# Routed blocks of a mixture-of-experts layer: a new order of the steps inside each round

### What is the reference?

```python
x = x + attention(layernorm(x))
xf = layernorm(x).reshape(-1, 1024)                 # 2048 tokens per core
logits = xf @ gate_w.T                              # 16 experts
_, topk_idx = top_k(logits + expert_bias, 2)        # 2 experts per token
topk_w = normalised sigmoid(logits) of the two
for e in range(16):                                 # inner width 512
    h = silu(xf @ w1[e].T + b1[e]) * (xf @ w3[e].T + b3[e])
    y = y + gatew[:, e:e+1] * (h @ w2[e].T + b2[e])
hs = silu(xf @ sw1.T + sb1) * (xf @ sw3.T + sb3)    # shared expert, width 1024
x = x + y + hs @ sw2.T + sb2
```

### Which lines change?

Round s now holds: the transposes of the rows of block s+1, W1 of block s, W3 of block s, the second layer of block s-2, and the transposes of the inner rows of block s-1. There is one more round, and the orders of ScalarE and VectorE follow. GpSimd issues the W2 gather of block s+1 in round s, behind the second layer of block s-2; before, it issued that of block s+2 in round s, behind the second layer of block s-1. Buffers, their number, and the work are the same.

```diff
--- before.py
+++ after.py
@@ -480,9 +480,9 @@
             if s + LANES < NBLK:
                 e.wait_ge(*pe.of("bh", s, 1))
                 gather_hidden(s + LANES)
-            if 1 <= s and s - 1 + LANES < NBLK:
-                e.wait_ge(*pe.of("by", s - 1))
-                gather_output(s - 1 + LANES)
+            if 2 <= s and s - 2 + LANES < NBLK:
+                e.wait_ge(*pe.of("by", s - 2))
+                gather_output(s - 2 + LANES)
             if s == NBLK - 3:
                 e.wait_ge(*pe.of("bh", s, 1))
                 e.dma_start(out=pieces(SW2), in_=pieces(W["sw2"])).then_inc(landed("sw2"), 16)
@@ -844,23 +844,20 @@
         block_transpose(0)
         e.wait_ge(*dve.of("shm", 31))
         e.wait_ge(*dve.of("b13", 1))
-        for s in range(NBLK + 1):
+        for s in range(NBLK + 2):
+            if s + 1 < NBLK:
+                block_transpose(s + 1)
+            elif s < NBLK + 1:
+                turn_gates(0 if s < NBLK else 2)
             if s < NBLK:
                 block_hidden(s, 0)
-            if s >= 1:
-                hidden_transpose(s - 1)
-            if s < NBLK:
-                if s + 1 < NBLK:
-                    block_transpose(s + 1)
-                else:
-                    turn_gates(0)
                 block_hidden(s, 1)
-            else:
-                turn_gates(2)
             if s == NBLK - 1:
                 turn_gates(1)
-            if s >= 1:
-                block_out(s - 1)
+            if s >= 2:
+                block_out(s - 2)
+            if 1 <= s <= NBLK:
+                hidden_transpose(s - 1)
         turn_gates(3)
 
         e.wait_ge(landed("sw2"), 16)
@@ -1060,20 +1057,20 @@
 
         xt_evict(0)
         e.wait_ge(*dve.of("b13", 1))
-        for s in range(NBLK):
-            e.wait_ge(*pe.of("bh", s, 0))
-            if s >= 1:
-                e.wait_ge(*dve.of("hm", s - 1))
-            e.activation(bsil, hidden_bank(s, 0)[:, :], AF.Silu).then_inc(*act.tick("bsi", s))
-            if s >= 1:
-                ht_evict(s - 1)
+        for s in range(NBLK + 1):
             if s + 1 < NBLK:
                 xt_evict(s + 1)
             else:
-                gates_evict(0)
-        gates_evict(1)
-        ht_evict(NBLK - 1)
-        gates_evict(2)
+                gates_evict(0 if s < NBLK else 2)
+            if s < NBLK:
+                e.wait_ge(*pe.of("bh", s, 0))
+                if s >= 1:
+                    e.wait_ge(*dve.of("hm", s - 1))
+                e.activation(bsil, hidden_bank(s, 0)[:, :], AF.Silu).then_inc(*act.tick("bsi", s))
+            if s == NBLK - 1:
+                gates_evict(1)
+            if s >= 1:
+                ht_evict(s - 1)
         gates_evict(3)
         for g in range(NTT):
             e.wait_ge(*dve.of("yadd2", g))
@@ -1472,19 +1469,19 @@
             e.tensor_copy(ybuf[s % NY][:, 0:512], pc[:, :]).then_inc(*dve.tick("yev0", s))
             e.tensor_copy(ybuf[s % NY][:, 512:1024], pd[:, :]).then_inc(*dve.tick("yev", s))
 
-        for s in range(NBLK + 1):
+        for s in range(NBLK + 2):
+            if s == NBLK - 1:
+                e.memset(gateT[0][0:32, :], 1.0).then_inc(*dve.tick("gone0"))
+                e.wait_ge(*pe.of("btr", NBLK - 1))
+                e.memset(gateT[1][0:32, :], 1.0).then_inc(*dve.tick("gone"))
+            if s >= 2:
+                evict_y(s - 2)
             if s < NBLK:
                 e.wait_ge(*act.of("bsi", s))
                 e.wait_ge(*pe.of("bh", s, 1))
                 if s >= 1:
                     e.wait_ge(*pe.of("htr", s - 1))
                 e.tensor_tensor(hrow, hidden_bank(s, 1)[:, :], bsil, ALU.mult).then_inc(*dve.tick("hm", s))
-            if s == NBLK - 1:
-                e.memset(gateT[0][0:32, :], 1.0).then_inc(*dve.tick("gone0"))
-                e.wait_ge(*pe.of("btr", NBLK - 1))
-                e.memset(gateT[1][0:32, :], 1.0).then_inc(*dve.tick("gone"))
-            if s >= 1:
-                evict_y(s - 1)
 
         def shared_out(ts):
             pc, pd = ybanks(ts)
```

### What did one profiled run look like?

The page is one execution under the profiler, slowest core; times in us unless marked ns, Lnnn a source line. Parts: engine busy times, 40 slices in busy tenths (PEclk is TensorE's granted clock), DMA queues, the critical chain, the costliest instruction groups (busy, mean ns, idle before and its releaser), DMA issues.

```text
span 873.5 us, 12088 instructions; the slowest of 8 cores (859.0 to 873.5 us)
## 1 busy us (share of the span) xinstructions
PE 737.3 (84%) x4046; PEld 337.3 (39%) x4046; DVE 379.3 (43%) x635; ACT 247.7 (28%) x414; POOL 267.5 (31%) x304
## 2 busy tenths in 40 slices
PE   1467899999799999899895799489889889879983
PEld 1332333334445444444452354235445434333331
DVE  5865734437655467442131132113223213235767
ACT  2567413354441421122221133123222223220000
POOL 0480000000011300043464355335556545306431
PEclk9879999999999999999998899989999999989997
DMA  9999999999989999999679988983983988777997
GB/s 262 258 153 108 110 119 108 108 109 121 144 117 168 137 140 114 108 203 239 147 254 245 196 231 250 245 174 106 254 209 97 277 200 265 180 160 256 306 307 310
DMA packets 54107, 163.64 MB, mean 187 GB/s; under 512 B 19817, under 2 KB 19945, under 8 KB 49440
## 3 DMA queue, kind: packets, MB, share of 16 engines
q0 software_dynamic: 39136, 115.45, 74.2%
q1 hardware_dynamic: 10368, 33.25, 10.7%
q10 hardware_dynamic: 4544, 14.16, 4.4%
HBM read 328.50 MB, written 66.58 MB: 452 GB/s over the span
## 4 chain that ended last, share of the span: by engine, by line
PE 57%; DMA 22%; DVE 9%; issue 7%; ACT 3%; POOL 2%; DVEq 0%; SPq 0%; ACTq 0%; POOLq 0%
DMA fmA<-w,hbuf 9%; PE psH L542 7%; PE psA L542 6%; PE psB L542 6%; DMA warena<-w,hbuf 6%; DMA fmA<-y_dr,hbuf 5%; PE psG L542 5%; PE psC L554 4%; PE psD L555 4%; PE psD L542 3%; PE psE L561 3%; PE psF L692 2%; DMA biasf<-biases 2%; PE psH L693 2%; PE psC L732 2%
## 5 line engine op out<-in xcount | busy, mean ns | idle before, releaser
L410 POOL DMA_DIRECT2D warena<-sw x2 | 1.1, 548 | 221.8 <-PE psE L561 221.8
L1481 DVE TENSOR_TENSOR hbuf<-psH,scr 128x512 bf16<-128x512 f32 x23 | 15.9, 692 | 113.8 <-PE psH L542 59.2
L554 PE MATMUL psC<-fmA,hbuf 128*128 128x512 bf16 x124 | 47.9, 386 | 13.8 <-DMA fmA<-w,hbuf 10.2
L1481 DVE TENSOR_TENSOR hbuf<-psB,scr 128x512 bf16<-128x512 f32 x24 | 16.6, 692 | 95.5 <-PE psB L542 72.4
L429 POOL DMA_INDIRECT stage<-ln_dr,hbuf x24 | 24.1, 1006 | 106.3 <-DVE hbuf L1446 57.5
L1046 ACT COPY hbuf<-psE 128x1024 bf16<-128x1024 bf16 x47 | 47.9, 1019 | 26.3 <-PE psE L561 9.3
L1067 ACT ACTIVATE scr<-psG 128x512 f32<-128x512 f32 x23 | 13.7, 597 | 140.8 <-PE psG L542 102.6
L502 POOL DMA_INDIRECT fmA<-y_dr,hbuf x32 | 34.3, 1070 | 58.1 <-DMA y_dr<-pPT 24.1
L555 PE MATMUL psD<-fmA,hbuf 128*128 128x512 bf16 x124 | 48.0, 387 | 0.0
L561 PE MATMUL psE<-idbf,stage 128*128 128x128 bf16 x304 | 26.4, 237 | 20.7 <-DVE stage L1132 20.7
L1067 ACT ACTIVATE scr<-psA 128x512 f32<-128x512 f32 x24 | 14.3, 597 | 102.0 <-PE psA L542 83.8
(11 more groups left out here) (386 smaller groups left out, 1741.1 us busy)
## 6 DMA issues: line engine op xcount, KB each, us to landing
w_bf<-w13a POOLq DMA_DIRECT2D x64, 448.0 KB, 77.8
y_dr<-hbuf SPq DMA_DIRECT2D x16, 512.0 KB
y_dr<-pPT SPq DMA_DIRECT2D x16, 512.0 KB
out<-xres ACTq DMA_DIRECT2D x16, 512.0 KB
y_dr<-scr SPq DMA_DIRECT2D x15, 512.0 KB
warena<-sw POOLq DMA_DIRECT2D x3, 2048.0 KB, 17.4
xres<-x_in SPq DMA_DIRECT2D x4, 1024.0 KB, 24.9
xres<-x_in ACTq DMA_DIRECT2D x3, 1024.0 KB, 19.1
```

The source lines that it names most:

```text
L554: e.matmul(pc, l, rc[i], start=opens, stop=closes)
L1481: e.tensor_tensor(hrow, hidden_bank(s, 1)[:, :], bsil, ALU.mult).then_inc(*dve.tick("hm", s))
```

### How fast was the old version?

| | us |
|---|---|
| median of 3 runs | 869.27 (868.13 to 870.61) |
| the profiled execution, its own time | 875.08 |
| its span, slowest core | 873.5 (cores 859.0 to 873.5) |
| PE busy | 737.3 (84%) |
| DVE / ACT / POOL busy | 379.3 / 247.7 / 267.5 |
| mean granted TensorE clock of the cores | 0.945 to 0.952 of full speed |
| DMA moved | 163.64 MB, mean 187 GB/s |

### What happened to the run time?

The edit saved 1.1% of the run time.

The changed kernel takes 862.36 us (median, 856.63 to 890.99), the kernel before 870.61 us in the runs beside it. The ratio is 0.9893 with a 95% interval of 0.9852 to 0.9935, that is 1.1% faster. It lies inside the predicted range, and forecast and measurement point the same way.

The account below looks back on a forecast made before the run. TensorE was taken to bound the routed stage only between expert changes, the rest lying in weight-gather bursts. Five bursts at 3.3 us give 16, two thirds 11 us, against about 1 us at the end: 859 us, range 847 to 872.

Parts of the forecast that it names:

- an undisturbed round cannot be shortened, 6.3 us: Routed stage between expert changes: TensorE is busy 19.96 of 20 us, a round takes 6.3 us, no wait left to remove.
- the time lies in the bursts of weight gathers: Where lanes change experts together, DMA engines are full and TensorE waits: 23.3 us for W1/W3, 10.2 us for W2.
- one round of slack pays about two thirds of 5 x 3.3 us, 11 us: TensorE goes one round further in each of five bursts, 3.3 us each; two thirds of 16 us taken, 11 us.
- 3 us for the rows and stores that an extra round moves: In a burst, deducted from the up to 6.3 us gained, for the extra round's own transfers.
- W1/W3 waits come first in a burst and are not helped: Waits for first-layer weights that open a burst stay; hence only two thirds of 16 us was taken.
- the way to 877 us: W2, asked for later, lands last; DMA idles at burst ends, two bursts grow 4 us each; chance of slower 0.17.
- the end costs 1 us more: Extra round at the end: the last second layer has to wait for its eviction, about 1 us.
- part of the lost clock comes back: In bursts, where the granted clock was 0.80 from 460 to 480 us, part would return; no size given.

### Why was the prediction right, and where it was not?

The main cause of the measured outcome: the second layer runs two blocks back. Its W2 can so be gathered behind one more W1/W3 gather without coming too late, and TensorE stands still less when lanes change experts together. With this part alone, on the order of the kernel before, the ratio was 0.9888 (0.9840 to 0.9936); the whole change has 0.9893 (0.9852 to 0.9935), about 9 us. In the traces TensorE's waits for weights fell from 38.9 to 30.0 us, mean of the cores: W1/W3 from 30.9 to 12.2, W2 up from 8.0 to 17.8. These 8.9 us are no exact account of the 9 us, since the two traced executions lie 17 us apart: the waits for the gates fell by 3.8 us as well, all waits of TensorE by 11.6, and the granted clock rose.

**That an undisturbed round cannot be shortened, 6.3 us: right.** Before and after, 121 instructions fill 20 us, at a granted clock of 1.00 and 0.95. The order of transposes, evictions and halves inside a round has no wait there to take away.

**That the time lies in the bursts of weight gathers, and that one round of slack pays about two thirds of 5 x 3.3 us, 11 us: right in direction and about right in sum.** Bursts stayed DMA bound (share 1.02 between 480 and 500 us), and the mean DMA share of the stage rose only from 0.85 to 0.88. That the sum came so close is in part luck. Its 3 us for the rows and stores that an extra round moves had no row behind it: at the DMA share of 0.59 of an undisturbed stretch, 6.3 us hold 3.7 us of transfers, an estimate that leaves 2.6 us a burst and 9 us for two thirds. Measured in the rounds ahead of the last block's second layer, the waits for weights fell by more than either, from 38.9 to 23.2 us a core; the end of the stage then gave 6.8 us of it back, as told below.

**That W1/W3 waits come first in a burst and are not helped: wrong, and this is the step that failed.** They fell by 18.7 us a core, and all that was gained at the weights was gained there; W2 waits grew by 9.8. The prediction named the new place in the queue, but counted only slack behind the burst. With the second layer left two back and each W2 gather put ahead of the W1/W3 gather again, W1/W3 waits rose to 40.0 us and the ratio to 1.0174; that kernel also asks for W1/W3 3 us later, and with all gathers 3 us later in the sequence of the change the ratio was 1.0013. So the lateness by itself takes back the gain, and by these times W2's place ahead of W1/W3 costs another 1.0174 / 1.0013, about 1.6%. The size of this second part stays open, as the summed waits for weights of the two kernels, on the four cores that can be compared, are only 2 us apart (45.8 and 44.0). The Trainium skill, in DMA: Bandwidth & Descriptors, section Two DMAs through the same engine are not ordered, states that within one queue of a DMA engine descriptors start in order. The traces are in keeping with that: on those cores, with W1/W3 asked for equally late, they were waited for 39.9 us with W2 ahead of them and 28.2 us with W2 behind, while W2, but for the last block's, was waited for 0 and 8.3 us.

**That the later request for W2 might turn a burst's end into DMA idle (the way to 877 us): it did not happen, since the use moved too.** With the W2 gather moved one round later and its use left where it was, W2 waits were 47.1 us and the ratio 1.0203. The later gather by itself loses 2%; with the later use it gains.

**That the end costs 1 us more: wrong both ways.** The prediction missed a wait of 4.2 us on every core, in the last round, on the eviction of the first turned gates, though the list of waits of core 1 that it read from holds this one too. The wait hung on two memsets that VectorE did only behind its last product. The change does them first. With the memsets alone moved, the ratio was 0.9961 (0.9923 to 0.9999), 3.4 us; the interval nearly reaches 1. Against that, the stretch from the last first-layer matmul to the last second-layer matmul grew from a mean of 11.8 to 16.6 us. One second layer more lies in it, and on seven of the eight cores a new wait: the last W2 gather (block 46) is now issued behind the load of the shared expert's second layer. This wait is 6.8 us in the mean, two thirds of all by which W2 waits grew; ahead of it they grew only from 8.0 to 11.0 us. Timeline of the changed kernel on core 6, a matmul of the last block but one and two of the last:

```profile
738.67 0.38 PE L554 MATMUL psC<-warena,hbuf 128*128 128x512 bf16 x1
...
755.28 0.59 PE L554 MATMUL psC<-fmA,hbuf 128*128 128x512 bf16 x1 [15.79 <-DMA fmA<-w,hbuf]
...
756.09 0.63 PE L554 MATMUL psC<-fmA,hbuf 128*128 128x512 bf16 x1
```

TensorE stands 15.79 us. Behind that wait the matmuls take 0.63 us instead of 0.38, and the granted clock is 0.50 between 755 and 758 us, against 1.00 between 735 and 739: the lower of the clock's two levels, 1.2 instead of 2.4 GHz. The Trainium skill, in TensorE: Matmul & The Clock Gate, section What's actually happening, names these two levels and has the lower one follow idle time; the trace agrees, with 0.50 behind a wait of 15.79 us. On this core the kernel before waited 9.8 us too, for the bias rows that are loaded behind the same weights, so the new wait is in part an old one at another place. Putting that W2 gather ahead of the shared load wasn't tried.

**That part of the lost clock comes back: right.** The mean granted clock from 410 to 770 us rose from 0.944 to 0.962, and it moves with the idle time in the other kernels (0.931 with 50 us of waits for weights, where the W2 gather alone was moved later; 0.956 with 29, where the second layer alone was moved back).

**Left open.** The parts do not add up: 0.9888 x 0.9961 = 0.985, at the lower edge of the interval of the whole. Turning the rows first, with its memsets, gave 0.9900 (0.9826 to 0.9974) by itself, as much as the second layer's step back, in a wider interval; so that step is shown to be enough for the gain, not to be the only way to it. The time of a kernel is that of its slowest core, and each core has its own sequence of expert changes, so gains on different cores need not meet. Whether the new order inside the round adds anything to the second layer's step back isn't settled by these intervals; the kernel with that step alone was as fast.

### What carries over to other kernels?

When weights are gathered ahead in bursts through one queue, order the gathers by when their consumer needs them, and if one of them is moved back, move its use back by as much: the later gather alone lost 2% here, together with the later use it gained 1%. A wait that lands on a new tensor (W2 for W1/W3) is no failure; add up all waits for the queue before judging, and then look at the time too, as the sum alone did not account for it everywhere here. Look once at the last round of a pipelined loop, where work that no round needs can stand behind its last product (two memsets cost 3.4 us), and where a prefetch can have slipped behind a large load (6.8 us of waiting a core).

### What did the runs show of the hardware?

With all gathers asked for some 3 us later in the sequence of the change, the kernel took 1.2% longer, about 10 us, while the longest gathers on a chain took 24 to 25 us from issue to use. With some five bursts on a core's chain of waits, an estimate, that is 2 us of the 3 in each. And the lag of the request alone says little: in the kernel before, in the changed one and in that with W2 gathered a round later, W1/W3 gathers were issued a median of 0.8 us behind the end of W3, which frees their buffer, while the waits for them were 30.9, 12.2 and 3.0 us a core.
